# Cross attention with 64-row score tiles, a softmax split between ScalarE and VectorE, and row sums folded on POOL

**Profile.** The page is one execution under the profiler, slowest core; times in us unless marked ns, Lnnn a source line. Parts: engine busy times, 40 slices in busy tenths (PEclk is TensorE's granted clock), DMA queues, the critical chain, the costliest instruction groups (busy, mean ns, idle before and its releaser), DMA issues. The chain is left out here.

```text
span 3554.5 us, 50775 instructions
## 1 busy us (share of the span) xinstructions
PE 2562.0 (72%) x17568; PEld 1843.1 (52%) x17568; DVE 2111.9 (59%) x4825; ACT 1193.3 (34%) x3275; POOL 692.2 (19%) x725
## 2 busy tenths in 40 slices
PE   5776899999983666509999990233333999999972
PEld 3554555555552444309899890132222666666641
DVE  5776788888884555620000004799986555555559
ACT  1221445545541333202222220344442443443320
POOL 1000222332222222160000006211220111111112
PEclk9998999999996777759999995556566999999995
DMA  2000000000004000041121114000001000000001
GB/s 62 1 0 18 26 23 22 22 22 25 26 10 159 11 12 10 11 139 32 55 84 60 55 55 123 8 0 1 1 0 42 18 18 17 17 18 19 19 7 42
DMA packets 106469, 114.68 MB, mean 32 GB/s; under 512 B 26721, under 2 KB 97181, under 8 KB 105060
## 3 DMA queue, kind: packets, MB, share of 16 engines
q1 hardware_dynamic: 100580, 100.17, 9.6%
q0 software_dynamic: 5760, 12.87, 1.2%
HBM read 78.07 MB, written 36.76 MB: 32 GB/s over the span
## 5 line engine op out<-in xcount | busy, mean ns | idle before, releaser
L1464 DVE COPY ex_y<-ex_ps_y 112x512 f32<-112x512 f32 x40 | 27.6, 691 | 564.6 <-PE ex_ps_y L1431 564.6
L779 PE MATMUL ca_scores<-ca_qm,ca_kT 128*125 128x448 f32 x768 | 318.3, 550 | 15.0 <-DVE ca_es L708 15.0
L1431 PE MATMUL ex_ps_y<-moe_w,ex_hT 128*112 128x256 f32 x1280 | 282.9, 379 | 0.0
L1421 PE MATMUL ex_ps_h<-ex_xT,moe_w 128*128 128x224 f32 x1280 | 251.8, 355 | 1.1 <-ACT ex_xT L1445 1.1
L1431 PEld LDWEIGHTS ex_ps_y<-moe_w,ex_hT 128*112 128x112 f32 x1280 | 223.3, 177 | 46.8
L1421 PEld LDWEIGHTS ex_ps_h<-ex_xT,moe_w 128*128 128x128 f32 x1280 | 244.6, 192 | 4.6 <-ACT ex_xT L1445 1.5
L705 DVE TENSOR_REDUCE ca_mx<-ca_scores 125x8 f32<-125x896 f32 x192 | 207.9, 1083 | 32.2 <-PE ca_scores L779 30.5
L1453 ACT ACTIVATE ex_hT<-ex_ps_h 128x448 f32<-128x448 f32 x160 | 86.9, 543 | 408.8 <-PE ex_ps_h L1421 408.8
L1865 PE MATMUL gr_ps_q<-ident_bf,gr_qb 112*128 112x112 bf16 x64 | 8.9, 294 | 293.6 <-DVE gr_qb L1764 293.6
L708 DVE TENSOR_TENSOR ca_es<-ca_scores,ca_mx 125x896 f32<-125x896 f32 x192 | 209.5, 1091 | 6.6
L779 PEld LDWEIGHTS ca_scores<-ca_qm,ca_kT 128*125 128x125 f32 x768 | 136.1, 187 | 147.2 <-issue 138.3
(11 more groups left out here) (442 smaller groups left out, 5895.7 us busy)
## 6 DMA issues: line engine op xcount, KB each, us to landing
moe_w<-L_ffn_moe_w SPq DMA_DIRECT2D x16, 1024.0 KB
ca_ct<-ctx SPq DMA_DIRECT2D x32, 375.0 KB
lc_ct<-ctx SPq DMA_DIRECT2D x32, 375.0 KB
expert_in<-ma_zeros SPq DMA_DIRECT2D x7, 1280.0 KB
ex_xr<-expert_in SPq DMA_DIRECT2D x40, 224.0 KB
expert_out<-ex_y SPq DMA_DIRECT2D x40, 224.0 KB
rows_a_x<-x SPq DMA_DIRECT2D x8, 448.0 KB
x<-rows_a_x SPq DMA_DIRECT2D x32, 112.0 KB
```

The lines of the kernel that those rows point to most:

```text
L779: last = nc.tensor.matmul(ps_s[0:TN, 2 * i + h, 0:W4], kT[:, p, i, t * TN:(t + 1) * TN], qm[:, p, i, 4 * h:4 * h + 4].rearrange("p h n -> ...
L1421: last = nc.tensor.matmul(ps_h[h][:, j * R2:(j + 1) * R2], w1s[:, p // PER, i, f * P:(f + 1) * P], xT[:, p % 2, i], start=i == 0, stop=i = ...
L1431: last = nc.tensor.matmul(ps_y[p % 2][0:S, b * D:(b + 1) * D], hT[:, p % 2, f, b * S:(b + 1) * S], w2s[:, p // PER, f], start=f == 0, stop ...
```

**Timings so far.**

- time, median of 3: 3557.05 us (3556.93 to 3563.46)
- the profiled execution: its own time, its span: 3556.23 us, 3554.5 us
- busy share of the span: PE, DVE, ACT, POOL: 72%, 59%, 34%, 19%
- cross attention, first subtraction to last weighted sum: 373.4 to 1063.1 us
- one batch to the next (L840, at 700.60 and 722.12 us): 21.52 us
- granted TensorE clock, 540 to 1000 us: 1.00

**Computes.**

```python
q = (queries @ Wq + bq).reshape(N, L, H, D)       # N=32, L=112, H=16, D=16
k = (keys @ Wk + bk).reshape(N, S, H, D)          # S=375
v = (values @ Wv + bv).reshape(N, S, H, D)
sm = jnp.einsum('nlhd,nshd->nlhs', q, k) / math.sqrt(D)
sm = jax.nn.softmax(sm, axis=1)                   # over the 112 queries
attn = jnp.einsum('nlhs,nshd->nlhd', sm, v).reshape(N, L, H * D)
return attn @ Wo + bo                             # added to x
```

**Patch.**

- The query is masked into 4 slots instead of 8, with heads 0 to 3 of a half on partitions 0 to 63 and heads 4 to 7 on 64 to 127; each score matmul contracts over its own 64 partitions, and the two of a unit write two PSUM banks.
- The unit of work between the engines is one half of 8 heads of one chunk. Its heads 4 to 7 are exponentiated by ScalarE straight from PSUM with the negated maximum as bias and a sum as it goes; heads 0 to 3 are shifted by VectorE and exponentiated in one instruction.
- POOL adds the two halves of each of the 8 rows that VectorE has to sum (folded), and VectorE sums 56 elements of each in place of 112.
- The norm of x moves from VectorE to POOL; the factor 1/4 of the scores moves into the query's copy; the values go in two parts; the stages' order is new; and the pipelines are unrolled over all 32 batches.

```diff
+        self.link(self.nc.gpsimd.tensor_tensor(c["head16_half"][:], c["head16"][:, 0:4], c["head16"][:, 4:8], ALU.add))
...
+    HB = HC // 2
...
-        qm = sb("qm", [P, 2, DC, HC, S])
+        qm = sb("qm", [P, 2, DC, HB, S])
+        half = sb("half", [TN, 2, DC, 4, S // 2])
...
         @block.vector
...
-                        nc.vector.tensor_reduce(top, scores, AX.X, ALU.max).then_inc(max_done[i], 1)
-                        dve.wait_ge(max_done[i], TC * n(k, p) + t + 1)
-                        after(k, p, dve, av_done[t])
-                        nc.vector.tensor_tensor(es[:, t, i * HC * S:(i + 1) * HC * S].rearrange("t (b h n) -> t b h n", b=2, h=4),
-                                                scores, top.unsqueeze(3).to_broadcast([TN, 2, 4, S]),
-                                                ALU.subtract).then_inc(sub_done[i], 1)
+            def shifted(t, i):
+                def fn(_, b):
+                    scores = ps_s[0:TN, 2 * i:2 * i + 2, 0:W4].rearrange("t b (h n) -> t b h n", h=4)
+                    top = mx[:, t, HC * i:HC * (i + 1)].rearrange("t (b h) -> t b h", b=2)
+                    dve.wait_ge(s_done[i], unit(b, t))
+                    after(b, dve, av_done[t])
+                    V.tensor_reduce(top, scores, AX.X, ALU.max, negate=True).then_inc(max_done[i], 1)
+                    dve.wait_ge(max_done[i], unit(b, t))
+                    V.tensor_tensor(es[:, t, i * HC * S:i * HC * S + W4].rearrange("t (h n) -> t h n", h=4), scores[:, 0],
+                                    top[:, 0].unsqueeze(2).to_broadcast([TN, 4, S]), ALU.add).then_inc(sub_done[i], 1)
+            def summed(t):
+                def fn(_, b):
+                    ch.begin()
+                    dve.wait_ge(fold_done, unit(b, t))
+                    heads = half[:, (TC * b + t) % 2]
+                    after(b, dve, vn_done[t])
+                    ch.link(V.tensor_reduce(es_sum[:, t].rearrange("t (i h) -> t i h", i=DC)[:, :, 0:4], heads, AX.X, ALU.add))
+                    V.reciprocal(rs[:, t], es_sum[:, t]).then_inc(sum_done[t], 1)
...
-            pipeline(dve, NB, [(shifted(0), 2), (summed(2), 3), (shifted(1), 2), (summed(0), 2), (values, 1), (norm, 0),
-                               (summed(1), 2), (residual, 3), (shifted(2), 2)])
+            pipeline(dve, NB, [(shifted(0, 0), 2), (shifted(0, 1), 2), (summed(2), 3), (shifted(1, 0), 2), (summed(0), 2),
+                               (shifted(1, 1), 2), (shifted(2, 0), 2), (summed(1), 2), (residual, 3), (values01, 1),
+                               (shifted(2, 1), 2), (values2, 1)], NB)
         @block.tensor
...
+            def scores(t, i):
+                def fn(_, b):
                     if t == 0:
+                        pe.wait_ge(kc_done[i], b + 1)
+                        pe.wait_ge(qm_done, DC * b + i + 1)
+                    if unit(b, t) > 1:
+                        pe.wait_ge(sub_done[i], unit(b, t) - 1)
+                        pe.wait_ge(direct_done[i], unit(b, t) - 1)
+                    for h in range(2):
+                        r = slice(64 * h, 64 * (h + 1))
+                        last = nc.tensor.matmul(ps_s[0:TN, 2 * i + h, 0:W4], kT[r, b % 2, i, t * TN:(t + 1) * TN],
+                                                qm[r, b % 2, i].rearrange("p h n -> p (h n)"), start=True, stop=True)
+                    last.then_inc(s_done[i], 1)
...
-            pipeline(pe, NB, [(scores(0), 2), (transposed, 1), (weighted(1), 3), (scores(1), 2), (project, 1),
-                              (weighted(2), 3), (output, 3), (scores(2), 2), (weighted(0), 2)])
+            pipeline(pe, NB, [(scores(0, 0), 2), (weighted(1), 3), (scores(0, 1), 2), (transposed, 1), (scores(1, 0), 2),
+                              (weighted(2), 3), (project(0), 1), (scores(1, 1), 2), (project(1), 1), (output, 3),
+                              (scores(2, 0), 2), (values01, 1), (weighted(0), 2), (scores(2, 1), 2), (values2, 1)], NB)
         @block.scalar
...
+            def exps(t, i):
+                def fn(_, b):
+                    act.wait_ge(max_done[i], unit(b, t))
+                    after(b, act, av_done[t])
+                    for h in range(HC * i + 4, HC * (i + 1)):
+                        last = A(es[:, t, h * S:(h + 1) * S], ps_s[0:TN, h // 4, (h % 4) * S:(h % 4 + 1) * S],
+                                 ACT.Exp, bias=mx[:, t, h:h + 1], accum_out=es_sum[:, t, h:h + 1])
+                    last.then_inc(direct_done[i], 1)
+                    act.wait_ge(sub_done[i], unit(b, t))
+                    part = es[:, t, i * HC * S:i * HC * S + W4]
+                    A(part, part, ACT.Exp).then_inc(exp_done[t], 1)
...
-            pipeline(act, NB, [(exps(0), 2), (copy_t, 1), (copy_kq, 1), (exps(1), 2), (copy_a, 3), (exps(2), 2)])
+            pipeline(act, NB, [(exps(0, 0), 2), (exps(0, 1), 2), (copy_t, 1), (exps(1, 0), 2), (copy_a, 3), (copy_kq(0), 1),
+                               (exps(1, 1), 2), (copy_kq(1), 1), (exps(2, 0), 2), (exps(2, 1), 2)], NB)
         @block.gpsimd
...
+            def norm(_, b):
+                after(b, g, t_done)
+                G.tensor_scalar(xn[:], rows.batch(b), m.mv[:, b, 0:1], m.rs[:, b:b + 1], ALU.subtract, ALU.mult).then_inc(xn_done, 1)
...
-                    nc.gpsimd.tensor_tensor(qm[:, p, i], qb[:, i].unsqueeze(1).to_broadcast([P, HC, S]),
-                                            c["head16"][:].unsqueeze(2).to_broadcast([P, HC, S]),
-                                            ALU.mult).then_inc(qm_done, 1)
+                    G.tensor_tensor(qm[:, b % 2, i], qb[:, i].unsqueeze(1).to_broadcast([P, HB, S]),
+                                    c["head16_half"][:].unsqueeze(2).to_broadcast([P, HB, S]), ALU.mult).then_inc(qm_done, 1)
...
+            def folded(t):
+                def fn(_, b):
+                    g.wait_ge(exp_done[t], DC * (b + 1))
+                    if unit(b, t) > 2:
+                        g.wait_ge(sum_done[(t + 1) % TC], b + (t == 2))
+                    heads = es[:, t].rearrange("t (i h n) -> t i h n", i=DC, h=HC)[:, :, 0:4]
+                    G.tensor_tensor(half[:, (TC * b + t) % 2], heads[:, :, :, 0:S // 2], heads[:, :, :, S // 2:S], ALU.add).then_inc(fold_done, 1)
...
-            pipeline(g, NB, [(normalized(2), 3), (normalized(0), 2), (mask_q, 1), (biased, 2), (normalized(1), 2)])
+            pipeline(g, NB, [(folded(2), 3), (normalized(2), 3), (norm, 0), (folded(0), 2), (normalized(0), 2), (mask_q, 1), (biased, 2), (folded(1), 2), (normalized(1), 2)], NB)
```

More of the change, by code:

```diff
@@ L201, in constants @@
     c["head16"] = sb("head16", [P, 8])
+    c["head16_half"] = sb("head16_half", [P, 4])
     c["before"] = sb("before", [P, P])
@@ L636, in cross_attention, with after, unit @@
         c_ready = two("c_ready")
[L637 to L641, removed]
+        vm_zero, stats_done = sem("vm_zero"), sem("stats_done")
+        xn_done, t_done, xcT_done, qm_done, v01_done, v2_done, vb01_done, vb2_done = (
+            sem(m) for m in ("xn_done", "t_done", "xcT_done", "qm_done", "v01_done", "v2_done", "vb01_done", "vb2_done"))
+        s_done, max_done, sub_done, direct_done = (two(m) for m in ("s_done", "max_done", "sub_done", "direct_done"))
+        k_done, kc_done = two("k_done"), two("kc_done")
         exp_done, sum_done, vn_done, av_done = (per_chunk(m) for m in ("exp_done", "sum_done", "vn_done", "av_done"))
+        fold_done = sem("fold_done")
+        qb_done = two("qb_done")
         aT_done, o_done, xb_done, y_done = (sem(m) for m in ("aT_done", "o_done", "xb_done", "y_done"))
[L644 to L652, removed]
+        chain, bq_done = sem("chain"), sem("bq_done")
+        def after(b, eng, s, per=1, back=1):
+            if b >= back:
+                eng.wait_ge(s, (b - back + 1) * per)
+        def unit(b, t):
+            return TC * b + t + 1
         block = own.enter_context(nc.Block())
@@ L665, in _, with load, store @@
             sp.dma_start(bo[:], w["bo"].rearrange("(a n) -> a n", a=1).to_broadcast([S, D])).then_inc(weights, 16)
[L667 to L678, removed]
+            def load(_, b):
+                after(b, sp, t_done, 1, 2)
+                sp.dma_start(ct[:, b % 2], ctx[b].rearrange("(c t) n -> t c n", c=TC)).then_inc(c_ready[b % 2], 16)
+            def store(_, b):
+                sp.wait_ge(y_done, b + 1)
+                sp.dma_start(x_out[b], rows.batch(b)).then_inc(rows.stored, 16)
+            pipeline(sp, NB, [(load, 0), (store, 3)], NB)
             sp.wait_ge(rows.stored, 16 * NB)
@@ L682, in _ @@
         def _(dve):
+            V = nc.vector
             ch = Chain(dve, chain)
             rows.stats(dve, ch)
[L686 to L704, removed]
[L705 to L710 removed]
+            V.memset(es_sum[:], 0.0).then_inc(stats_done, 1)
@@ new lines, in values01, with values2 @@
+            def values01(_, b):
+                dve.wait_ge(v01_done, b + 1)
+                after(b, dve, vn_done[1], 1, 2)
```

(130 more changed lines are left out.)

52 lines of the change are left out of this document (23 added, 29 removed).

**Estimate beforehand.** TensorE bounds cross attention, VectorE close behind. TensorE falls from 20.6 to about 16 us a batch, with 2 us of new waits; 18.2 us a batch saves 3.3 us x 32, about 105 us: 3452 us, range 3405 to 3530.

**Outcome.** The edit saved 0.85% of the run time.

The change takes 3528.23 us (median of 4 runs, 3526.12 to 3533.63) against 3558.61 us for the kernel before in the same sessions: ratio 0.9915, 95% interval 0.9899 to 0.9931. It is faster, by 30 us; the prediction was 105 us, to 3452, with 3405 to 3530 as its range. The measured time lies just inside the range and the gain is less than a third of the forecast. The profiled execution took 3529.61 us, its span is 3527.9 us.

The account below looks back on a forecast made before the run.

Parts of the forecast that it names:

- the two row halves run together: Scores on TensorE: paired matmuls on different 64-row halves and PSUM banks overlap, taking some 4.7 us off a batch's 9.6.
- the prediction's way to the other side: Scores on TensorE: row tiles run one after another, PE stays 20.6 us, batch 22 us, 3575 us; slower given 0.10.
- TensorE at about 16 us: TensorE's work per cross-attention batch: falls from 20.6 to about 16 us through the scores' saving of some 4.7 us.
- Two microseconds of new waits: Between engines in cross attention: an allowance of 2 us a batch for later-freed score banks and a longer row-sum path.
- the row sum's path: Softmax row sum: passes exp, POOL, DVE and POOL again; part of the 2 us allowed for new waits.
- The other wait that it named: Score banks in PSUM: free only after ScalarE's four direct heads; part of the 2 us allowed for new waits.
- The forecast batch of 18.2 us: Cross attention: a batch takes 18.2 us, saving 3.3 us x 32, about 105 us, to 3452 us.
- TensorE as the bound, with VectorE close behind: Steady cross attention before the change: PE busy 440.61 of 460 us, DVE 406.32; PE still leads afterwards.
- The batch before: 21.5 us: Cross attention in the kernel before: one batch takes 21.5 us, the starting point for the 3.3 us saving.
- VectorE about 14: VectorE per batch: from 19 to about 14 us, giving up half of six subtractions, longer row sums and the norm.
- POOL under 10: POOL per batch: loses half of the masking, gains three folds and the norm, and stays under 10 us.
- ScalarE 13.5: ScalarE per batch: gains 8 more accumulating heads, perhaps 0.33 us each from PSUM with bias, ending near 13.5 us.

Follow-up runs that it names:

- the reordered kernel: The change with bias, residual and ScalarE's context copy moved earlier, and TensorE weighting chunk 2 after the first projection: 3439.5 us, 0.9652 of before.

**Why the prediction was right in direction and wrong in size.**

The prediction said: TensorE bounds cross attention; row tiles, a split softmax and a moved norm take its work from 20.6 to about 16 us a batch of 21.5; 2 us of new waits come in; 18.2 us a batch, 3452 us in all. Measured: 3528 us, a gain of 30 us for 105. That this lies inside the stated range, 2 us from its end, is in part luck: the batches of cross attention gave only 17 us of the gain.

**The main cause.** The change took 3.0 us of TensorE's work and 4.9 us of VectorE's out of each batch, but put the stages in an order that closes a chain through all four engines, on which TensorE waits 3.33 us a batch: 1.75 us for the residual, which stands behind a row sum on VectorE, and that behind a fold, a bias and a mask on POOL; and 1.58 us for the scaled values of chunk 2. Moving the bias and the residual ahead of the mask and the sum, with no work changed, took the kernel from 3528 to 3480 us; two more moves, ScalarE's copy and one weighted sum, took it to 3439 us, with TensorE's idle time at 0.51 us a batch. The 89 us that came back were never an engine's work.

**That the two row halves run together: right, and mis-sized.** The prediction halved the scores' 9.6 us of TensorE's time a batch and took off 4.7. Four instructions that took 1.55 us from their start to the next start now take 0.95, so a batch's 24 go from 9.3 to 5.7 us: 3.6 saved. With both matmuls on the same 64 rows the four take 1.70 us, TensorE is busy 21.77 us a batch and the kernel takes 3629 us, so it is the overlap that saves; without it the prediction's way to the other side, 3575 us, would have come true and worse. The Trainium skill, "TensorEngine Tiling (Array Packing)", section Theoretical Speedup, gives up to 2x for a contraction of at most 64. The trace has 0.39 / 0.24 = 1.6x.

**TensorE at about 16 us: too low by 1.3.** It measured 17.28. The prediction started from 20.6, where the mean batch had 20.27, and took 4.7 off, where 3.0 came off. Of the 1.7 us that are missing, 1.1 is the scores. The other 0.6 is in other instructions. About half of it can be read: three transposes right behind a score unit take 0.54 us for 0.48, and two groups of four query projections, which also have another place in the order, 0.70 for 0.59 each. The transposes stay at 0.54 where the halves do not overlap, so that part goes with the 64-row tiles and not with the overlap. The Trainium skill, "TensorEngine Tiling (Array Packing)", section Key Properties, says that changing the tiling mode drains the engine. That would fit, and no run here tests it by itself.

**Two microseconds of new waits: too low by 1.3.** This was a guess, not worked out, and it is the step that failed most plainly. The waits measured 3.33 us. The prediction named the row sum's path (exponential, POOL, VectorE, POOL) but did not walk it in the order of the four stage lists, and so did not see that the residual stands behind it. The other wait that it named, for a score bank until four direct exponentials are done, does not show among TensorE's waits. By the durations of the trace after, the mask (0.93 us), the bias (0.72), the fold (1.13), the sum with its reciprocal (0.87) and the residual (0.36) make 4.0 us; TensorE's work between the output product and the weighted sum of chunk 0 is one score unit, 0.95, and the values, 1.99. That is 1.1 us of the wait of 1.75, and the mask starts some 0.7 us after the product ends.

The forecast batch of 18.2 us (16 and 2 make 18.0; the prediction has no term for the other 0.2) against 20.61 measured is 77 us over 32 batches, about as much as 3528 is above 3452. That they agree so well is chance: the forecast counted its saving from 21.5 us, which is 11 us too much over 32 batches, and some 13 us of the gain came from outside these batches, which nobody forecast.

**TensorE as the bound, with VectorE close behind: half right.** With the row tiles alone put into the kernel before, TensorE falls from 20.27 to 17.12 us a batch and the time only to 3545 us: VectorE is then busy 18.56 us of 20.76. Before the change both were near the limit, which fits that each part alone gives little (the split with TensorE unrelieved, in the change's order, took 3629 us); whether VectorE or the order of stages held the first of these back was not tried.

**The batch before: 21.5 us was one interval.** The mean over 31 batches is 21.15, so 18.2 us would have saved 94 us and not 105.

**VectorE about 14, POOL under 10: right; ScalarE 13.5: close.** They measured 13.82, 9.3 and 14.1 us a batch. VectorE's is right in part by luck: the prediction's own terms (3.0 for the subtractions, 2.5 for the sums, and the norm, which took 0.48, off 19) make 13.0, and the short sums took 0.62 us each in place of 0.5. The direct exponential from PSUM with a bias starts every 0.33 us, as estimated. POOL's norm takes 1.22 us where VectorE took 0.48, which the estimate did not name; POOL had the room.

**The fold.** It is good where it stands: without it the change takes 3546 us. The longer sum (1.07 us for 0.62) is on the chain, while the fold was largely in the shadow of the next maximum; that lengthens TensorE's waits by 0.21 us a batch. The other 0.33 us is TensorE's work, slower at a granted clock of 0.98. In the reordered kernel it makes no difference (3438.9 for 3439.5 us).

**What to carry to other kernels.**

Where work is taken off the busiest engine in a software pipeline, the new time is the new busy time plus the waits in the new order; walk each stage list once around the loop and ask of every stage what it stands behind, not only what it needs. Here a stage that frees a shared bank, a residual of 0.36 us, stood behind a stage that waits for another engine; moving it and the bias ahead gave 48.6 us. No engine was over 84% busy after the change, and moving four stages in all added no work and brought three times what the change did.

**What the runs showed of the hardware.**

- Two fp32 matmuls of 64 rows on different halves and banks ran together: 0.24 us for each of their instructions of 448 columns. On the same half an instruction took 0.42 us, and with 128 rows 0.39.
- A wait can cost TensorE more than its length. After a wait of 2.05 us, in the change without the fold and with bias and residual moved ahead, the granted clock was on average 0.62 (727 to 731.5 us), and four projections that take 1.44 us took 2.23. Over 540 to 920 us the clock was 0.95 with these waits, and 0.94 with the fold done twice, which has waits of 3.04 us; TensorE's busy time a batch rose from 17.2 us to 17.96 and 18.53 for the same instructions. In the change, with waits of 1.75 and 1.58 us, falls were few: the clock rounds to 1.00 over 540 to 920 us and was 0.96 over 700 to 740. Not each wait of 2.05 us was followed by a fall, and what decides it was not tried.
